# Per-head exponentials with their sums on ScalarE, inputs in two buffers, and a new order of all engines in a decoder layer

**Trace summary.** One profiled execution on the slowest core, in us unless ns is written; L12 is line 12 of the kernel. 1 busy time (PEld: TensorE's weight loads), 2 busy tenths in 40 slices (PEclk: granted clock), 3 DMA queues, 4 the chain that ended last, 5 costly groups with the idle time before them and its releaser, 6 DMA issues.

```text
span 581.5 us, 14508 instructions
## 1 busy us (share of the span) xinstructions
PE 477.4 (82%) x4768; PEld 390.1 (67%) x4768; DVE 446.3 (77%) x1269; ACT 293.0 (50%) x674; POOL 349.0 (60%) x418
## 2 busy tenths in 40 slices
PE   3438589998887898998889889898889889897874
PEld 2316367776766777776768677786768667775764
DVE  5556476979787787879688787878788786878664
ACT  1116355454646465564637455464737465554531
POOL 3037275676657576576658576666657576666634
PEclk9999689999999999999899999999999999999998
DMA  7100040401305040402204040411305050401230
GB/s 180 41 0 19 0 104 7 92 20 45 65 5 116 2 113 7 110 10 60 60 1 118 2 113 7 98 23 47 73 1 119 1 113 8 99 22 42 44 90 21
DMA packets 47149, 30.50 MB, mean 52 GB/s; under 512 B 15570, under 2 KB 47076, under 8 KB 47076
## 3 DMA queue, kind: packets, MB, share of 16 engines
q1 hardware_dynamic: 45768, 29.18, 22.1%
q10 hardware_dynamic: 1308, 0.40, 0.3%
HBM read 27.21 MB, written 2.36 MB: 51 GB/s over the span
## 4 chain that ended last, share of the span: by engine, by line
POOL 23%; issue 23%; DVE 17%; PE 11%; ACT 5%; DMA 4%; SPq 2%; DVEq 1%; POOLq 0%; ACTq 0%
POOL prob L1383 7%; DMA x_T<-in_xT 4%; POOL hidden_w L1391 4%; POOL rstd L1351 3%; DVE hidden L1133 3%; PE rows L426 2%; DVE stats L982 2%; POOL mean_shift L1355 2%; POOL neg L1371 2%; PE upper L570 2%; POOL rms L1342 2%; POOL x_bo L1337 2%; DVE y L976 1%; DVE silu_g L1123 1%; PE upper L621 1%
## 5 line engine op out<-in xcount | busy, mean ns | idle before, releaser
L1391 POOL TENSOR_TENSOR hidden_w<-hidden,weight_rows 128x256 f32<-128x256 f32 x128 | 92.5, 730 | 53.0 <-PE upper L621 47.1
L1383 POOL TENSOR_TENSOR prob<-logit,gprob 128x1232 f32<-128x1232 f32 x32 | 82.9, 2589 | 40.1 <-issue 40.1
L1376 POOL TENSOR_TENSOR logit<-logit,neg_max 128x1232 f32<-128x1232 f32 x32 | 72.1, 2252 | 39.0 <-DVE neg_max L1021 20.3
L621 PE MATMUL upper<-w_down_half,hidden_w 128*128 128x128 f32 x512 | 76.3, 282 | 1.8 <-POOL hidden_w L1391 1.8
L621 PEld LDWEIGHTS upper<-w_down_half,hidden_w 128*128 128x128 f32 x512 | 65.0, 191 | 8.9 <-POOL hidden_w L1391 7.2
L1351 POOL TENSOR_TENSOR rstd<-var_eps,minus_half_power 128x2 f32<-128x2 f32 x48 | 34.2, 713 | 50.0 <-DVE var_eps L992 50.0
L788 ACT ACTIVATE prob_T<-rows 77x512 f32<-77x512 f32 x112 | 60.8, 587 | 5.8 <-PE rows L542 5.6
L542 PE MATMUL rows<-ident,prob 128*77 128x128 f32 x448 | 58.7, 277 | 3.3 <-POOL prob L1383 3.3
L542 PEld LDWEIGHTS rows<-ident,prob 128*77 128x77 f32 x448 | 50.7, 149 | 7.9 <-POOL prob L1383 4.3
L1013 DVE TENSOR_TENSOR logit<-rows,neg 128x616 f32<-128x616 f32 x64 | 49.0, 790 | 6.6 <-PE rows L533 6.1
L783 ACT ACTIVATE logit<-logit 128x1232 f32<-128x1232 f32 x32 | 39.4, 1232 | 22.6 <-POOL logit L1376 22.6
(11 more groups left out here) (147 smaller groups left out, 1086.7 us busy)
## 6 DMA issues: line engine op xcount, KB each, us to landing
weight_rows<-v_scratch SPq DMA_DIRECT2D x32, 512.0 KB, 6.3
x_T<-in_xT SPq DMA_DIRECT2D x16, 128.0 KB, 2.2
x_tok<-in_x SPq DMA_DIRECT2D x16, 128.0 KB, 6.5
out_x<-y_out SPq DMA_DIRECT2D x16, 128.0 KB, 1.9
ctx_T<-in_ctxT SPq DMA_DIRECT2D x16, 77.0 KB, 6.1
mask_i<-in_mask SPq DMA_DIRECT2D x16, 77.0 KB, 5.8
gprob<-in_gp SPq DMA_DIRECT2D x16, 77.0 KB, 2.1
w_gate<-in_gate SPq DMA_DIRECT2D x1, 512.0 KB, 5.3
```

What stands on the lines that cost most here:

```text
L621: mm = pe.matmul(ps("down")[:, D * b:D * b + D], h[:, j % 2, P * b:P * b + P], w_down_half[:, j, :], start=(j == 0 and b == 0), stop=(j == ...
L1376: pool.tensor_tensor(logit[:, b, :, :], logit[:, b, :, :], spread(neg_max[:, b, :], P, H2, SK), ALU.add)\
L1383: pool.tensor_tensor(prob[:, b, :, :], logit[:, b, :, :], gprob[:, b, :].unsqueeze(1).broadcast_to([P, H2, SK]), ALU.mult)\
L1391: pool.tensor_tensor(hidden_w[:, j % 2, :], hidden[:, j % 2, :], weight_rows[:, j, :], ALU.mult)\
```

**Timings so far.**

- time, median of 3: 580.3 us
- the profiled execution's own time / its span: 583.34 us / 581.5 us
- busy over the span: TensorE, its weight loads: 477.4 us, 390.1 us
- busy over the span: VectorE, ScalarE, GpSimd: 446.3, 293.0, 349.0 us
- instructions: TensorE, VectorE, ScalarE, GpSimd: 4768, 1269, 674, 418
- busy in 264 to 392 us (128 us): TensorE, VectorE, ScalarE, GpSimd: 113.38, 105.07, 70.18, 82.87 us
- busy in 552 to 582 us (30 us), the same: 18.15, 15.31, 8.75, 12.27 us
- granted TensorE clock, whole run / 264 to 392 us: 0.983 / 0.99
- two successive x_T loads in the chain of waits: at 306.01 and 337.97 us
- DMA: 30.50 MB, mean 52 GB/s

**Reference program.**

```python
q = _split_heads(query @ wq_k + wq_b, 16)
k = _split_heads(key_in @ wk_k + wk_b, 16)
v = _split_heads(value @ wv_k + wv_b, 16)
logits = jnp.einsum('bhqd,bhkd->bhqk', q, k) / sqrt(8)
logits = logits + ((1.0 - mask) * -1e9)[:, None]
attn = jax.nn.softmax(logits, axis=-1)
attn = attn * group_prob[:, None]
out = jnp.einsum('bhqk,bhkd->bhqd', attn, v)     # then @ wo_k + wo_b

x = _layernorm(x + _L0_attn_ref(x, ...))
x = _layernorm(x + _L0_xattn_ref(x, ctx, ctx, group_prob, mask, ...))
x = _layernorm(x + _L0_ffn_ref(x, ...))
```

**Change tried.** ScalarE no longer takes one exponential over all 16 heads of a sequence. It takes 16 instructions of 128 x 77, one a head, each with the head's negated maximum as its bias and with the sum of its results written beside them. VectorE's sums and GpSimd's subtraction go. GpSimd's product with group_prob is cut in two halves of eight heads. x_tok, ctx_T, gprob and mask_i get a second buffer. The pipeline is one turn deeper (LAST_LAG 5, 21 turns), and the order of every engine's turn and of the tenants of the PSUM banks is a new one.

```diff
-LAST_LAG = 4
+LAST_LAG = 5
 TENANTS = {
-    0: [("energies", 0, 2), ("probT", 3, 3), ("probT", 6, 3), ("gate_up", 5, 4), ("logits", 0, 2), ("logits", 4, 2),
-        ("gate_up", 1, 3)],
+    0: [("gate_up", 3, 5), ("logits", 0, 3), ("logits", 4, 3), ("energies", 0, 2), ("gate_up", 8, 5),
+        ("gate_up", 1, 4)],
...
-        ctx_T = sb("ctx_T", [P, KT])
-        gprob = sb("gprob", [P, GB, SK])
-        mask_i = sb("mask_i", [P, GB, SK], I32)
+        ctx_T = sb("ctx_T", [P, 2, KT])
+        gprob = sb("gprob", [P, 2, GB, SK])
+        mask_i = sb("mask_i", [P, 2, GB, SK], I32)
...
             def load_context(i):
-                sp.wait_ge(v2_done, at(i, 1, 0))
-                sp.wait_ge(k2_done, at(i, 1, 0))
-                sp.dma_start(ctx_T[:, :], ctxT[:, i * GB:i * GB + GB, :].rearrange("p b k -> p (b k)"))\
+                sp.wait_ge(ctx_in, at(i, 16, 0))
+                sp.wait_ge(v2_done, at(i, 1, -1))
+                sp.wait_ge(k2_done, at(i, 1, -1))
+                sp.dma_start(ctx_T[:, i % 2, :], ctxT[:, i * GB:i * GB + GB, :].rearrange("p b k -> p (b k)"))\
...
-            def exp_second(i, b):
-                act.wait_ge(shifted_ready, at(i, GB, b + 1))
-                act.activation(logit[:, b, :, :], logit[:, b, :, :], ACT.Exp).then_inc(exp2_ready, 1)
+            def exp_second(i, b, m):
+
+                act.wait_ge(max_ready, at(i, GB, b + 1))
+                act.wait_ge(inv_ready, at(i, 1, 0))
+                for n in range(M2 * m, M2 * m + M2):
+                    e = act.activation(logit[:, b, n, :], logit[:, b, n, :], ACT.Exp, bias=neg_max[:, b, n:n + 1],
+                                       accum_out=prob_sum[:, b, n:n + 1])
+                e.then_inc(exp2_ready, 1)
...
-            def sum_probs(i, b):
-                dve.wait_ge(exp2_ready, at(i, GB, b + 1))
-                dve.wait_ge(inv_ready, at(i, 1, 0))
-                dve.tensor_reduce(prob_sum[:, b, :], logit[:, b, :, :], X, ALU.add).then_inc(sum_ready, 1)
...
-            def shift(i, b):
-                pool.wait_ge(max_ready, at(i, GB, b + 1))
-                pool.tensor_tensor(logit[:, b, :, :], logit[:, b, :, :], spread(neg_max[:, b, :], P, H2, SK), ALU.add)\
-                    .then_inc(shifted_ready, 1)
-
-            def group_prob(i, b):
+            def group_prob(i, b, c):
+                h = H2 // 2
                 pool.wait_ge(gp_in, at(i, 16, 16))
-                pool.wait_ge(exp2_ready, at(i, GB, b + 1))
+                pool.wait_ge(exp2_ready, at(i, GB * RG, RG * b + RG // 2 * (c + 1)))
                 pool.wait_ge(probT_done, at(i, GB * M2, M2 * (b + 1 - GB)))
-                pool.tensor_tensor(prob[:, b, :, :], logit[:, b, :, :],
-                                   gprob[:, b, :].unsqueeze(1).broadcast_to([P, H2, SK]), ALU.mult)\
+                pool.tensor_tensor(prob[:, b, h * c:h * c + h, :], logit[:, b, h * c:h * c + h, :],
+                                   gprob[:, i % 2, b, :].unsqueeze(1).broadcast_to([P, h, SK]), ALU.mult)\
                     .then_inc(prob_ready, 1)
```

More of the change, by code:

```diff
@@ L214, in decoder_layer @@
         rms_ready, rms_eps_ready = sem("rms_ready"), sem("rms_eps_ready")
-        logit_ready, max_ready, sum_ready, inv_ready, att2_ready, y2_ready, x2_lo_ready = (
-            sem(n) for n in ("logit_ready", "max_ready", "sum_ready", "inv_ready", "att2_ready", "y2_ready",
+        logit_ready, max_ready, inv_ready, att2_ready, y2_ready, x2_lo_ready = (
+            sem(n) for n in ("logit_ready", "max_ready", "inv_ready", "att2_ready", "y2_ready",
                              "x2_lo_ready"))
@@ L220, in decoder_layer @@
                              "y3_ready"))
-        x_bo_ready, k2_heads_ready, neg_ready, shifted_ready, prob_ready = (
-            sem(n) for n in ("x_bo_ready", "k2_heads_ready", "neg_ready",
-                             "shifted_ready", "prob_ready"))
+        x_bo_ready, k2_heads_ready, neg_ready, prob_ready = (
+            sem(n) for n in ("x_bo_ready", "k2_heads_ready", "neg_ready", "prob_ready"))
         hidden_w_ready = sem("hidden_w_ready")
@@ L328, in turn @@
                     load_x_T(t)
-                if runs(t, 2):
-                    load_rows(t - 2)
+                if follows(t, 1):
+                    load_x(t - 1)
+                if runs(t, 3):
+                    store_combine(t - 3)
+                    load_rows(t - 3)
+                if follows(t, 1):
+                    load_mask(t - 1)
+                    load_gprob(t - 1)
                 if follows(t, 0):
-                    load_x(t)
                     load_context(t)
[L334 to L339, removed]
+                if runs(t, 5):
+                    store_group(t - 5)
             load_x_T(0)
@@ L509, in context_keys @@
                 bank_free("k2", 0, i)
-                pe.matmul(ps("k2")[:, 0:KT], w_xk[:, :], ctx_T[:, :], start=True, stop=True).then_inc(k2_done, 1)
+                pe.matmul(ps("k2")[:, 0:KT], w_xk[:, :], ctx_T[:, i % 2, :], start=True, stop=True).then_inc(k2_done, 1)
             def context_values(i):
@@ L518, in context_values @@
                 for b in range(GB):
-                    pe.matmul(ps("v2")[0:SK, D * b:D * b + D], ctx_T[:, SK * b:SK * b + SK], w_xv[:, :],
+                    pe.matmul(ps("v2")[0:SK, D * b:D * b + D], ctx_T[:, i % 2, SK * b:SK * b + SK], w_xv[:, :],
                               start=(b == 0), stop=False, skip_group_check=True)
@@ L625, in turn @@
             def turn(t):
+                if runs(t, 5):
+                    gate_up(t - 5, 2)
                 if runs(t, 2):
-                    project_uv(t - 2)
+                    project_qk(t - 2)
+                if runs(t, 4):
+                    prob_transpose(t - 4, 0, 3)
+                    values_second(t - 4, 0, 0)
+                    values_second(t - 4, 0, 1)
+                if runs(t, 3):
+                    context_keys(t - 3)
+                if runs(t, 4):
+                    values_second(t - 4, 0, 2)
+                    prob_transpose(t - 4, 1, 0)
+                    values_second(t - 4, 0, 3)
+                    prob_transpose(t - 4, 1, 1)
+                    prob_transpose(t - 4, 1, 2)
+                    values_second(t - 4, 1, 0)
+                    prob_transpose(t - 4, 1, 3)
+                    values_second(t - 4, 1, 1)
+                    inverse_transpose(t - 4)
+                    values_second(t - 4, 1, 2)
+                    values_second(t - 4, 1, 3)
@@ new lines, in turn @@
+                if runs(t, 5):
+                    gate_up(t - 5, 3)
+                if runs(t, 4):
+                    output_second(t - 4)
+                if runs(t, 5):
+                    gate_up(t - 5, 4)
+                    gate_up(t - 5, 5)
+                if runs(t, 3):
+                    x1_transpose(t - 3)
+                if runs(t, 5):
+                    expert_down(t - 5, 0)
+                if runs(t, 3):
+                    queries_second(t - 3)
+                if runs(t, 5):
+                    gate_up(t - 5, 6)
@@ new lines, in turn @@
+                if runs(t, 3):
+                    logits(t - 3, 0)
+                if runs(t, 5):
+                    expert_down(t - 5, 1)
+                    expert_down(t - 5, 2)
+                    gate_up(t - 5, 7)
+                    expert_down(t - 5, 3)
+                if runs(t, 4):
+                    x2_transpose(t - 4)
+                if runs(t, 3):
+                    logits(t - 3, 1)
+                if runs(t, 5):
+                    expert_down(t - 5, 4)
+                if runs(t, 4):
+                    router(t - 4)
@@ L628, in turn @@
+                if runs(t, 2):
+                    energies(t - 2)
+                    project_uv(t - 2)
+                if runs(t, 5):
+                    gate_up(t - 5, 8)
+                if runs(t, 3):
+                    context_values(t - 3)
+                if runs(t, 5):
+                    expert_down(t - 5, 5)
+                    expert_down(t - 5, 6)
+                if runs(t, 2):
+                    values_first(t - 2)
                 if runs(t, 3):
@@ L643, in turn @@
[L643 to L654, removed]
@@ L683, in turn @@
[L683 to L698, removed]
@@ L699, in turn @@
[L699 to L709, removed]
+                    sum_squares(t - 2)
+                if runs(t, 4):
+                    combine_transpose(t - 4)
@@ L711, in _ @@
+                if runs(t, 5):
+                    expert_down(t - 5, 7)
+                if runs(t, 4):
+                    gate_up(t - 4, 1)
+                if runs(t, 5):
+                    expert_down(t - 5, 8)
+                if runs(t, 3):
+                    prob_transpose(t - 3, 0, 2)
             pe.wait_ge(consts_pool, POOL_CONSTS)
@@ L840, in turn @@
             def turn(t):
-                if runs(t, 2):
-                    values_out(t - 2)
-                    copy_probs(t - 2, 0, 0)
```

(212 more changed lines are left out.)

218 lines of the change are left out of this document (33 added, 185 removed).

**Outcome.** The edit saved 3.6% of the run time.

The changed kernel takes 559.7 us (median of 4, 557.83 to 561.2) beside 580.8 us for the kernel before on the same chip: ratio 0.964, 95% interval 0.958 to 0.969, 3.6% faster. 562 us was predicted. Ratios and intervals leave out runs more than 1.5% above the fastest of their kernel, so that they can differ a little from the quotient of the medians. The profiled execution took 557.83 us, its span is 555.8 us.

A forecast was written before the change was run, and what follows sets the result against it. The prediction took TensorE as nearest to bounding the kernel, busy 28.3 of a 32 us turn. From 580 us it took 26 for shorter turns and added 8 for the ends: 562 us, range 538 to 602 us.

The forecast's parts named there:

- TensorE bounds, and ScalarE comes close to it but does not pass it: Steady turn of 32 us: TensorE, busy 28.3 us, is nearest to bounding; ScalarE rises from 17.5 to 26.3 to 29.5 us.
- A head costs 353 ns, and its sum up to 100 more: ScalarE's new exponentials: 204 + 63 + 86 = 353 ns a head of 77, plus up to 100 ns for writing its sum.
- The wait for ctx_T goes with the second buffers: TensorE's wait for the context's load, 14.2 us in all, blamed on ctx_T's one buffer, goes with second buffers.
- The relief of VectorE and GpSimd comes back through TensorE's waits: 72.1 us taken from GpSimd and 45.5 from VectorE, 4.5 and 2.8 a turn, pay back only through TensorE's waits.
- The strongest way to the other side: Writing a sum costs 250 ns or more: ScalarE needs over 34 us a turn, about 620 us; chance of slower 0.30.
- The sum: Adding up the whole kernel's forecast: 580 - 26 + 8 = 562 us.
- A turn of 30.4 us from 32: Steady turn: about 1.6 of TensorE's 3.7 idle us go, 16 x 1.6 = 26 us gained.
- 8 us at the ends: Start and end of the run: the deeper pipeline costs a part of a turn with little overlap, about 8 us.
- two waits: TensorE's idle time: 14.2 us for ctx_T's load, 11.7 us for logits' banks that VectorE's mask addition clears late.

**Why the prediction was right, and where its steps were not.**

The main cause: TensorE, which has the most to do, waits less. Over ten full turns its idle time fell from 38.7 to 12.6 us, 3.9 to 1.3 us a turn, its busy time did not fall (288.7 and 292.6 us), and the turn fell from 32.7 to 30.5 us. What went are short waits on the fixed order: in these ten turns 10.0 us for the load of ctx_T, the context; at the logits 7.6 and 5.7 us for PSUM banks that VectorE clears behind hidden, its products for the experts, and behind logit, its mask additions; 5.1 us for att_T, the attention's normalized result. Of these 0.6 us for hidden are left, and 2.3 are new at the energies. It is the new order with its depth and its buffers that removes them, for with the old softmax put back into it they are gone too, but for 1.5 us for hidden; but there other waits took their place, and TensorE stood idle for 3.5 us of a turn of 34.2. So the gain comes from the parts acting together under an order made for them, and from no tried part of them: with the second buffers alone the kernel took 587.0 us beside 585.5, with the new exponentials alone 719.3 us, with both in the old order 718.7 us, and with the new order, depth and buffers but the old softmax (its steps placed by hand) 612.7 us. All together take 559.7 us.

*TensorE bounds, and ScalarE comes close to it but does not pass it.* Right. In the steady stretch TensorE is busy for 122.69 of 128 us, ScalarE for 111.46, 26.7 us a turn where 26.3 to 29.5 was forecast. With ScalarE's reads of the sums left out it was busy for 100.15 us, the turn over 13 turns stayed at 30.7 us, and the kernel took 556.4 us, ratio 0.958 to the kernel before where the change has 0.964; the intervals (0.950 to 0.966 and 0.958 to 0.969) overlap.

*A head costs 353 ns, and its sum up to 100 more.* Right for the two prices; together they come out just under the forecast, at 343 ns, since neighbours overlap. The exponential's row is 347 ns; the read of the sum has a row of 189 ns, but rows overlap. Sixteen heads in a row start 0.343 us apart with the read, as the first and the last of such a row show ((352.45 - 347.30) / 15):

```profile
347.30 0.36 ACT L788 ACTIVATE logit<-logit,neg_max 128x77 f32<-128x77 f32 x1 [0.40 <-DVE neg_max L1036]
...
352.45 0.34 ACT L788 ACTIVATE logit<-logit,neg_max 128x77 f32<-128x77 f32 x1
```

Without the read they start 0.251 us apart (sixteen take 4.11 us, the last of them 0.35), so the read costs 92 ns. The Trainium skill, page "ScalarE: Activation LUTs", section "What ACT_TABLE_LOAD costs", has about 280 ns and 0.833 ns an element for an instruction with a bias from memory, and an overlap of about 93 ns between neighbours. By these figures I estimate 344 ns for 77 elements and 251 ns from one head to the next; the rows of 347 ns and the 251 ns without the read agree with both.

*The wait for ctx_T goes with the second buffers.* Wrong in its cause: it went, but not by the buffers. With the buffers alone the wait was 15.6 us over the whole run, where it was 14.2, and the kernel took 587.0 us beside 585.5. The in-order load queue stands at the store of the experts' mixing weights until late in TensorE's turn, and the load comes 3.7 us behind that store with one buffer and 3.5 with two. The wait went because the new order, with a second buffer to load into, loads for a group that TensorE takes up a turn later. With one buffer again and that load for the next turn TensorE waited 6.4 us for it in every turn, and the kernel took 704.8 us.

*The relief of VectorE and GpSimd comes back through TensorE's waits.* True only under the new order, and there as the absence of new waits. In the old order the relief left the waits for hidden, logit and att_T nearly as they were (7.5, 5.6 and 3.8 us in ten turns, where they were 7.6, 5.7 and 5.1), and came with 16 heads in a block of 5.5 us where one exponential of 1.2 us had stood; behind these blocks TensorE waited 4.1 and 2.8 us a turn, and the kernel became 23% slower. I charged ScalarE's extra work to its busy share, and should have charged it to what stands behind it in its order as well.

*The strongest way to the other side: a sum that costs 250 ns or more makes ScalarE the bound, 620 us.* That ScalarE's new work can cost the whole gain was right, the mechanism was another. The price measured was 92 ns, and ScalarE does not have to be full for it: in the 719 us kernel it was busy for 60% of the span, as long as in the good one (429.8 and 428.9 us). With the changed kernel's own work, only the second sequence's four pieces of four heads in one block, the time was 660.0 us.

*The sum.* A turn of 30.4 us from 32, 26 us over 16 turns, less 8 us at the ends: 18 us gained. The 32 was read from one pair of loads in the chain; the mean over 13 turns is 32.8, and it fell to 30.7. So the term that was mis-sized is the turn, 2.1 us shorter where 1.6 was expected. Counted over all 16 turns, as the forecast did, the 27.1 us of the 13 turns make 33.3 us, and as the two profiled spans are 25.7 us apart, 7.6 us went elsewhere: the 8 us for the ends were about right. In all 21 us came by medians.

The number is in part luck. The forecast named two waits as the idle time, for ctx_T and for the mask additions at the logits, 25.9 us in the whole run or 1.6 of the 3.7 us idle in a turn, and its 1.6 us a turn is just what they make. Nearly half of the idle time that went came from waits that it did not name: at the logits for hidden, 7.6 us down to 0.6 in ten turns, and for att_T, 5.1 down to none in the list, 12.1 of 26.1 us.

What is open: which of the new order's many moves brings how much of the 2.1 us a turn. One placement (the exponentials in four pieces) and one load's lead time were tried, the new depth was not varied by itself, and the old softmax was tried at one set of places in the new order only.

**What to carry to other kernels.**

Where each engine runs a fixed interleaved order, a change that takes work from two engines and gives some to a third can cost time until the order is made anew around it; here it cost 23%. Ask for each moved piece of work what stands behind it on its engine and which buffer or PSUM bank that releases, not only how busy the engine gets. Cut a long piece that moved to a busy engine into parts that fit between its other duties. A second buffer helps only if the load can also be issued earlier; look at what stands ahead of it in its queue.

**What the runs showed of the hardware.**

A stall of TensorE in each turn can cost more than its own length, by the clock. With the context's load a turn late, 6.43 us idle in a turn, the granted clock stood at 0.50 in the next 4 us and 0.66 in the 4 after. With the second sequence's 16 exponentials in one block on ScalarE, 3.79 us idle, it stood at 0.51 in 320 to 324 us, 2.5 us behind the stall. In the steady stretch of the changed kernel, 264 to 392 us, it was 0.99, and no wait there was above 0.7 us. Over ten full turns TensorE was busy for 326.19 and 332.35 us in the first two and for 292.63 in the changed kernel, for the same instructions: 3.4 and 4.0 us a turn more, beside 6.2 and 3.0 us of added idle time. So the two kernels landed at 705 and 660 us, where the stalls alone would have given less. The Trainium skill, page "TensorE: Matmul & The Clock Gate", section "What's actually happening", says that a hardware monitor sets the clock by how busy TensorE has been of late; these rows agree.

The sum beside an exponential is an instruction of its own, ACTIVATION_READ_ACCUMULATOR, with a row of 189 ns that costs 92 ns of ScalarE's time when it stands between two exponentials.

GpSimd's product in two halves takes 2 x 1387 ns where the whole took 2589 ns: a cut costs it 185 ns.
